# First tokens loaded in halves ahead of the weights, and an experts' stage on split operands

## The edit

In both projection stages the identity gets a semaphore of its own, the first 1024 tokens are loaded in two halves, one on GpSimd's queue and one on SyncE's queue behind the identity and ahead of the weights, and the first transposes wait only for these; the wait for the weights stands behind them. The transposes of a following batch are numbered to suit.

In the experts' stage both layers multiply split operands: each operand is written as a high part (a cast to float32r) and a low part (operand minus high part), and each product becomes three: high x high, high x low, low x high (`PARTS`). ScalarE makes all high parts (first weights, slot features, second weights, hidden features in four pairs), VectorE the low parts of weights and slot features, GpSimd the low parts of the hidden features, between its gathers of tile j+2 and its wait for the result of tile j. Hidden features and split weights have one buffer each, no longer two. The second layer loops over hidden blocks outside and over the two slot halves inside, with a bank for each half. The inversion of the places uses two sets of columns, not three, and `places` and its input lie in memory of other tensors.

```diff
@@ -200,8 +201,9 @@
                 pairs = [(w12, W["L1_w12"].rearrange("(c p) n -> p c n", p=P)), (wqkv, W["L1_wqkv"].rearrange("(c p) n -> p c n", p=P)),
                          (bqk, W["L1_bqk"]), (bv, W["L1_bv"].partition_broadcast(P)),
                          (scale16, W["L1_pscale"].partition_broadcast(P)), (jsign, W["jsign"])]
-            assert len(pairs) == NW - 1
-            sp.dma_start(ident[:, :], W["ident"]).then_inc(s_w, 16)
+            assert len(pairs) == NW
+            sp.dma_start(ident[:, :], W["ident"]).then_inc(s_ident, 16)
+            sp.dma_start(xin[:, TT // 2:TT, :], x_in[0].rearrange("(n p) d -> p n d", p=P)[:, TT // 2:TT, :]).then_inc(s_first[1], 16)
             for dst, src in pairs:
                 dst = dst[:, :, :] if len(dst.shape) == 3 else dst[:, :]
                 sp.dma_start(dst, src).then_inc(s_w, 16)
@@ -255,14 +257,14 @@
                     nc.gpsimd.tensor_tensor(out=nat[:, m + 1, c, n * BLK:(n + 1) * BLK], in0=full_piece(i),
                                             in1=nat[:, m, c, n * BLK:(n + 1) * BLK].bitcast(F32), op=ALU.subtract).then_inc(s_nat, 1)
-            load_tokens(0)
+            pool.dma_start(xin[:, 0:TT // 2, :], x_in[0].rearrange("(n p) d -> p n d", p=P)[:, 0:TT // 2, :]).then_inc(s_first[0], 16)
             nc.gpsimd.memset(values[:, :, :, :, 16:32], 0.0).then_inc(s_init, 1)
             pool.wait_ge(s_init, 1)
             nc.gpsimd.memset(values[:, :, :, :, 16:17], 1.0).then_inc(s_init, 1)
             with pool.Fori(0, NBATCH - 1) as b:
                 batch(b, b + 1)
             batch(NBATCH - 1, 0)
-            pool.wait_ge(s_xin, 16 * (NBATCH + 1))
+            pool.wait_ge(s_xin, 16 * NBATCH)
         @block.scalar
...
@@ -413,17 +415,20 @@
         @block.tensor
         def _(pe):
-            pe.wait_ge(s_w, 16 * NW)
-
-            def transpose_tokens(b):
-                pe.wait_ge(s_xin, b * 16 + 16)
+            def transpose_tokens(b, first=False):
+                if not first:
+                    pe.wait_ge(s_xin, b * 16 + 16)
                 for k in range(4):
+                    if first and k < 2:
+                        pe.wait_ge(s_first[k], 16)
                     for n in range(4):
                         t = 4 * (k % 2) + n
                         ins = nc.tensor.transpose(bank[:, 4 + k, n * P:(n + 1) * P], xin[:, t, (k // 2) * P:(k // 2 + 1) * P], ident[:, :])
                     ins.then_inc(s_tr, 1)
-            transpose_tokens(0)
+            pe.wait_ge(s_ident, 16)
+            transpose_tokens(0, True)
+            pe.wait_ge(s_w, 16 * NW)
             with pe.Fori(0, NBATCH) as b:
                 pe.wait_ge(s_te, b * 4 + 4)
...
@@ -447,7 +452,7 @@
                         else:
                             pe.wait_ge(s_pd, b * NPJ_DVE + n4)
                     if layer == 1 and kind == "lines" and i0 == i1 == 0:
-                        transpose_tokens(b + 1)
+                        transpose_tokens(b)
                     dst = bank[:, r % 4, :]
...
@@ -1373,8 +1378,8 @@
         x = S.sb("x", [P, NTILE, D])
         xn = S.sb("xn", [P, NTILE, D])
         xT = [S.sb(f"xT{i}", [P, DC, T]) for i in range(2)]
+        NPAIR = FC // 2
         bounds = S.sb("bounds", [P, NSUB + 1]); lanes = S.sb("lanes", [P, P]); lane = S.sb("lane", [P, 1]); spare = S.sb("spare", [P, NSUB]); tile_no = S.sb("tile_no", [P, NTILE])
-        places = S.sb("places", [P, 3, NTILE, NSUB], BF16)
         high_part = S.sb("high_part", [P, NTILE]); low_part = S.sb("low_part", [P, NTILE])
         token_f = S.sb("token_f", [P, NSUB]); free_f = S.sb("free_f", [P, NSUB]); target_f = S.sb("target_f", [P, NSUB])
         source = S.sb("source", [P, NSUB], I32); target = S.sb("target", [P, NSUB], I32)
...
         b2 = [S.sb(f"b2_{i}", [P, D]) for i in range(2)]
         xs = [S.sb(f"xs{i}", [P, SUB, D]) for i in range(2)]
-        xsT = [S.sb(f"xsT{i}", [P, DC, TS]) for i in range(2)]
-        hid = [S.sb(f"hid{i}", [P, FC, TS]) for i in range(2)]
+        xsT = S.sb("xsT", [P, DC, TS]); xsTp = [S.sb(f"xsTp{i}", [P, 2, DC, TS], F32R) for i in range(2)]
+        hid = S.sb("hid", [P, FC, TS]); hidp = S.sb("hidp", [P, 2, FC, TS], F32R)
+        w1p = S.sb("w1p", [P, 2, DC, FF], F32R); w2p = S.sb("w2p", [P, 2, FC, D], F32R)
         ys = [S.sb(f"ys{i}", [P, SUB, D]) for i in range(2)]
         bank = S.ps("bank", [P, 8, BLK])
+        in_half = xT[1][:, 1, :].bitcast(BF16)[:, 0:NTILE * NSUB].rearrange("p (t s) -> p t s", s=NSUB)
+        places = hid[:, :, :].rearrange("p f t -> p (f t)").bitcast(BF16)[:, 0:2 * NTILE * NSUB].rearrange("p (k t s) -> p k t s", k=2, s=NSUB)
         NC = 12
         TURNS = (NSLOT - 2) // 2
...
@@ -1470,11 +1480,13 @@
             def tile(j, turn, i, following, second):
                 if second:
                     e = expert_of(j + 2)
+                    hold(sp, s_w1l, j + 1, s_passed)
                     sp.wait_ge(s_ra, 4 * j + 4)
                     hold(sp, s_rv, 4 * j + 4, s_passed)
                     load_first(e, i)
-                hold(sp, s_ys, j + 1, s_passed)
+                hold(sp, s_ys, j + 2, s_passed)
                 if second:
+                    hold(sp, s_w2l, j + 1, s_passed)
                     load_second(e, i)
...
@@ -1492,8 +1504,9 @@
         @block.gpsimd
         def _(pool):
+            pool.sem_inc(s_hl, NPAIR)
             pool.wait_ge(s_place, 1)
-            nc.gpsimd.tensor_tensor(out=places[:, 1, :, :], in0=places[:, 0, :, :], in1=tile_no[:, :].unsqueeze(2).broadcast_to([P, NTILE, NSUB]),
+            nc.gpsimd.tensor_tensor(out=places[:, 0, :, :], in0=in_half[:, :, :], in1=tile_no[:, :].unsqueeze(2).broadcast_to([P, NTILE, NSUB]),
                                     op=ALU.mult).then_inc(s_wide, 1)
...
@@ -1514,7 +1527,11 @@
                 if j + 2 < NSLOT:
                     pool.wait_ge(s_t, j + 1)
                     load_slots(j + 2)
-                pool.wait_ge(s_ys, j + 1)
+                for n in range(NPAIR):
+                    f = slice(2 * n, 2 * n + 2)
+                    pool.wait_ge(s_hh, NPAIR * j + n + 1)
+                    nc.gpsimd.tensor_tensor(out=hidp[:, 1, f, :], in0=hid[:, f, :], in1=hidp[:, 0, f, :].bitcast(F32), op=ALU.subtract).then_inc(s_hl, 1)
+                pool.wait_ge(s_ys, j + 2)
                 for n in range(SUB):
                     nc.gpsimd.indirect_dma_start(out=result_d[:, :], out_offset=bass.IndirectOffsetOnAxis(ap=target[:, SUB * j + n:SUB * j + n + 1], axis=0),
...
@@ -1532,15 +1549,45 @@
             act.wait_ge(s_best, 1)
             nc.scalar.activation(alpha[:, :], best[:, :], ACT.Sigmoid).then_inc(s_alpha, 1)
             act.wait_ge(s_place, 1)
-            nc.scalar.activation(places[:, 2, :, :], places[:, 0, :, :], ACT.Identity, scale=lane[:, 0:1]).then_inc(s_lanes, 1)
+            nc.scalar.activation(places[:, 1, :, :], in_half[:, :, :], ACT.Identity, scale=lane[:, 0:1]).then_inc(s_lanes, 1)
+
+            def high_first(j, turn, i):
+                act.wait_ge(s_w1[i], 16 * turn + 16)
+                nc.scalar.copy(w1p[:, 0, :, :], w1[i][:, :, :]).then_inc(s_w1h, 1)
+
+            def high_second(j, turn, i, first=False):
+
+                act.wait_ge(s_w2[i], 32 * turn + 32)
+                if first is False:
+                    act.wait_ge(s_o, SUB * j)
+                nc.scalar.copy(w2p[:, 0, :, :], w2[i][:, :, :]).then_inc(s_w2h, 1)
+
+            def high_hidden(j, n):
+                act.wait_ge(s_ra if n < 2 else s_rv, 4 * j + 2 * (n % 2) + 2)
+                nc.scalar.copy(hidp[:, 0, 2 * n:2 * n + 2, :], hid[:, 2 * n:2 * n + 2, :]).then_inc(s_hh, 1)
             def tile(j, turn, i, following, second):
                 act.wait_ge(s_sm[i], 16 * turn + 16)
+                act.wait_ge(s_hl, NPAIR * j + NPAIR)
                 for f in range(FC // 2):
                     if f % 2 == 0:
                         act.wait_ge(s_h, 4 * j + f // 2 + 1)
-                    nc.scalar.activation(hid[i][:, f, :], hidden_bank(f), ACT.Relu, bias=small[i][:, f:f + 1]).then_inc(s_ra, 1)
-
+                    nc.scalar.activation(hid[:, f, :], hidden_bank(f), ACT.Relu, bias=small[i][:, f:f + 1]).then_inc(s_ra, 1)
+                    if f == 2:
+                        high_hidden(j, 0)
+                high_hidden(j, 1)
+                high_hidden(j, 2)
+                high_hidden(j, 3)
+                if following:
+                    high_first(j + 1, turn + i, 1 - i)
+                    act.wait_ge(s_xg, j + 2)
+                    nc.scalar.copy(xsTp[1 - i][:, 0, :, :], xsT[:, :, :]).then_inc(s_xh, 1)
+                    high_second(j + 1, turn + i, 1 - i)
+
+            high_first(0, 0, 0)
+            act.wait_ge(s_xg, 1)
+            nc.scalar.copy(xsTp[0][:, 0, :, :], xsT[:, :, :]).then_inc(s_xh, 1)
+            high_second(0, 0, 0, True)
             slot_tiles(act, tile)
             for gr in range(NGR):
...
@@ -1639,7 +1686,7 @@
```

(75 more changed lines are left out.)

## The program it belongs to

```python
# L1_ffn: E, D, F = 8, 256, 1024; x has 4096 tokens of 256 features
aff = x @ centroids.T
assign = argmax(aff, axis=1)                  # one expert for each token
for e in range(8):
    h = layernorm(xs, ln_g[e], ln_b[e])
    h = relu(h @ w1[e].T + b1[e])
    ye = xs + h @ w2[e].T + b2[e]
    y = y + where(es == e, ye, 0)             # es: expert of the sorted token
alpha = sigmoid(aff of the own expert)
out = alpha * y + (1 - alpha) * xs            # back in the tokens' order
```

## Baseline

| | before |
|---|---|
| median of 3 runs | 2295.39 us (2295.26 to 2300.92) |
| profiled execution | 2299.98 us, span 2298.4 us |
| mean granted TensorE clock | 0.890 |
| TensorE matmuls busy | 1851.9 us (81%) |
| VectorE / ScalarE / GpSimd busy | 1267.1 / 971.3 / 502.5 us |
| experts, first layer (L1760), 736 matmuls | 164.8 us busy, 1.2 us idle before them |
| experts, second layer (L1771), 736 matmuls | 162.7 us busy, 0.0 us idle before them |
| first transposes of a projection stage (L423) | 58.5 us idle before them, 45.4 of it until the load of jsign |

### Its profile

The page is one execution under the profiler, slowest core; times in us unless marked ns, Lnnn a source line. Parts: engine busy times, 40 slices in busy tenths (PEclk is TensorE's granted clock), DMA queues, the critical chain, the costliest instruction groups (busy, mean ns, idle before and its releaser), DMA issues. The chain is left out here.

```text
span 2298.4 us, 29243 instructions
## 1 busy us (share of the span) xinstructions
PE 1851.9 (81%) x10402; PEld 1237.6 (54%) x10402; DVE 1267.1 (55%) x2136; ACT 971.3 (42%) x2058; POOL 502.5 (22%) x475
## 2 busy tenths in 40 slices
PE   6837999999999148558747999999999467999990
PEld 3414555565554137435524555555554266888880
DVE  3547777766763485534465776766674253222225
ACT  2312766766667034333303666656566211111111
POOL 2330001001010167523310211313123202222220
PEclk9856999999999668888957999999999757999995
DMA  5886332332410423456793443433340235555544
GB/s 178 252 200 120 75 66 55 86 85 54 104 31 20 135 73 110 129 176 212 231 187 79 86 84 70 104 78 84 84 88 20 69 104 177 195 195 192 192 149 151
DMA packets 159363, 274.74 MB, mean 120 GB/s; under 512 B 18896, under 2 KB 97008, under 8 KB 159248
## 3 DMA queue, kind: packets, MB, share of 16 engines
q1 hardware_dynamic: 143328, 234.29, 38.0%
q0 software_dynamic: 10208, 30.94, 4.1%
q10 hardware_dynamic: 5712, 8.00, 1.7%
HBM read 180.62 MB, written 89.93 MB: 118 GB/s over the span
## 5 line engine op out<-in xcount | busy, mean ns | idle before, releaser
L779 ACT ACTIVATE at_probs<-at_bank 128x512 f32<-128x512 f32 (+3 forms) x1536 | 694.9, 493 | 473.6 <-PE at_bank L935 453.5
L824 DVE TENSOR_REDUCE at_mx<-at_bank 128x2 f32<-128x1024 f32 (+3 forms) x640 | 695.5, 1115 | 244.9 <-PE at_bank L895 152.4
L935 PE MATMUL at_bank<-at_qst,at_kst 128*128 128x512 f32 (+3 forms) x1536 | 528.0, 392 | 39.5 <-DMA at_qst<-at_sh 26.1
L895 PE MATMUL at_bank<-at_kst,at_qst 126*128 126x512 f32 (+3 forms) x1536 | 422.6, 374 | 89.3 <-DMA at_qst<-at_page 35.0
L935 PEld LDWEIGHTS at_bank<-at_qst,at_kst 128*128 128x128 f32 x1536 | 271.3, 190 | 316.2 <-ACT at_probs L779 254.0
L895 PEld LDWEIGHTS at_bank<-at_kst,at_qst 126*128 126x128 f32 x1536 | 265.7, 201 | 152.8 <-issue 66.3
L950 PE MATMUL at_bank<-at_probs,at_vaug 128*32 128x512 f32 (+3 forms) x3072 | 328.8, 500 | 0.7
L732 POOL TENSOR_SCALAR at_xr<-at_xr,at_mv,at_rstd 128x256 f32<-128x256 f32 x64 | 77.1, 1217 | 590.0 <-DVE at_rstd L812 590.0
L746 POOL TENSOR_SCALAR_AFFINE_SELECT at_probs<-at_probs 128x512 f32<-128x512 f32 x128 | 81.2, 634 | 499.8 <-ACT at_probs L779 499.8
L1760 PE MATMUL moe_bank<-moe_xsT,moe_w 128*128 128x256 f32 x736 | 164.8, 383 | 1.2 <-DVE moe_xsT L1670 1.2
L1542 ACT ACTIVATE moe_hid<-moe_bank,moe_small 128x256 f32<-128x256 f32 x92 | 38.5, 470 | 299.4 <-PE moe_bank L1760 299.4
(11 more groups left out here) (200 smaller groups left out, 1868.0 us busy)
## 6 DMA issues: line engine op xcount, KB each, us to landing
moe_w<-e_w1T SPq DMA_DIRECT2D x23, 1024.0 KB, 5.0
moe_w<-e_w2T SPq DMA_DIRECT2D x23, 1024.0 KB, 5.6
qk_parts<-pj_nat SPq DMA_DIRECT2D x64, 256.0 KB
v_parts<-pj_values SPq DMA_DIRECT2D x8, 2048.0 KB, 8.9
at_qst<-qk_parts SPq DMA_DIRECT2D x64, 256.0 KB
at_kst<-qk_parts SPq DMA_DIRECT2D x64, 256.0 KB
qk_parts<-pj_nat SPq DMA_DIRECT2D x32, 512.0 KB, 5.6
at_vaug<-v_parts SPq DMA_DIRECT2D x26, 512.0 KB, 6.5
```

The costliest lines, as they stand in the source:

```text
L779: nc.scalar.activation(probs[:, s % 3, j, off:], bank[:, e % 3, off:], ACT.Exp, scale=SCALE).then_inc(s_ex, 1)
L824: nc.vector.tensor_reduce(out=into, in_=src[:, :, 0:nj * w].rearrange("p b (n w) -> p b n w", n=nj), axis=AX.X, op=ALU.max).then_inc(s_rd, 1)
L895: ins = nc.tensor.matmul(dst[:, par, a * w:a * w + w], qst[G % NBUF][0:RMAX, j, qt * P:(qt + 1) * P], kst[G % NBUF][0:RMAX, j, c * BLK:c * ...
L935: nc.tensor.matmul(bank[:, e % 3, off:], kst[G % NBUF][:, j, kt * P:(kt + 1) * P], qst[G % NBUF][:, j, qb * BLK + off:(qb + 1) * BLK], sta ...
```

## On the chip

New time over old: 1.0635, so slower.

| | before | after |
|---|---|---|
| median, 4 runs each | 2297.22 us (2295.26 to 2300.92) | 2444.74 us (2438.25 to 2446.57) |
| profiled execution, span | 2298.4 us | 2442.2 us |
| mean granted TensorE clock | 0.890 | 0.863 |
| start of the first scatter of a result (experts) | 1934.4 us | 1925.9 us |
| mean tile, over the 22 that follow | 14.23 us | 21.15 us |

The kernel is slower by a ratio of 1.0635 (95% interval 1.061 to 1.0661). The two traces put it into one place: 8.5 us are gained ahead of the first scatter of the experts' stage, 22 tiles x 6.92 us = 152.2 us are lost in its loop, and the end is as long as before; together 143.8 us, the difference of the spans. The 21.15 us are a mean: from the second interval to the twentieth the tiles take 22.3, 21.5 and 21.1 us in turn, 21.6 us in the mean, and the last two intervals, in which no gather is left to do, 16.9 and 15.5 us.

What follows compares the result with a forecast made beforehand. A GpSimd loop from scatter to scatter was to replace TensorE as the experts' bound: 18.0 us plus 1.3 for the lower clock, 19.3 a tile. Over 22 tiles +110 us, projections -8, from 2295: 2397 us, range 2350 to 2430.

Steps and rivals of the forecast that it cites:

- a tile of 19.3 us: Experts' stage: one tile from scatter to scatter, 18.0 us plus about 1.3 us for the lower clock; 5.0 more than before.
- A loop through GpSimd takes the lead over TensorE: Experts' stage: subtractions behind gathers that wait for landed scatters make a scatter-to-scatter loop, 18.0 us; TensorE idles about 6 us.
- ScalarE's and VectorE's work: Experts' stage: some 9 us each a tile, by a rough estimate from tile widths, fitting inside the loop.
- Scatters and landing, 7.4 us: Experts' tile loop: two scatters take 2.3 us and their landing 5.1 us.
- Two gathers, 2.3 us: Experts' tile loop: two gathers on GpSimd after the landing take 2.3 us, a duration from the kernel before.
- Second layer at 5.8 us plus 1.3 us for the lower clock: Experts' tile: the second layer's 48 matmuls take 5.8 us; part runs at the lower clock after idling, about 1.3 us more.
- The sum: Experts' tile 19.3 us, 5.0 more than before, +110 us over 22 tiles; whole kernel 2295 + 110 - 8, about 2397 us.
- the other terms: Rest of the experts' tile loop: scatters 2.3, landing 5.1, first subtraction 1.3, its handovers 0.3, bias with handovers 0.9 us.
- The projection stages, -8 us: Both projection stages: first transposes and copies move in front of the weights' landing, about -4 us each, -8 in all.

## Looking back

### Why the prediction missed the size

The forecast was 2397 us, in a range of 2350 to 2430, out of a tile of 19.3 us; measured were 2444.74 us and a mean tile of 21.15 us. Its mechanism came true, and two terms of its tile were too small: the second gather, which VectorE's new subtraction stretches, and the second layer at a partly lower clock.

The main cause of the outcome is where GpSimd's four new subtractions stand: behind the gathers, which wait until the scatters of the previous tile have landed. Before, TensorE bounded the experts' tile at 14.23 us, and GpSimd's scatters, landing and gathers ran beside it. With the subtractions behind them, they and the second layer became one loop from scatter to scatter, and a tile took 21.15 us; over 22 tiles that is 152 us, and 144 us is the difference of the whole. With the same subtractions moved ahead of the wait for the scatters, and nothing else changed, the kernel took 2273.5 us in place of 2444.74, less than the 2301.66 us that the kernel before took beside it.

Point by point:

- **A loop through GpSimd takes the lead over TensorE.** Right. TensorE's wait ahead of the second layers went from 0.0 to 155.6 us, ended by GpSimd's subtractions. ScalarE's and VectorE's work (8.7 and 8.8 us in one tile, forecast some 9 each) did fit inside the tile; with the subtractions moved it fitted a tile of 13.8 us.
- **Scatters and landing, 7.4 us.** Right: 7.28 us in the tile looked at. The second scatter's instruction grew from 1.0 to 3.1 us, but its data landed no later, and with VectorE's subtraction of the second weights cut to a strip (the rest of that low part left out) it was back at 1.0 us and the time stayed at 2445.63 us.
- **Two gathers, 2.3 us.** This step failed. They took 4.3 us in the tile looked at: the second of them 3.00 us in place of 0.98, and 2.6 to 3.0 us in 19 of the 23 tiles. The 0.98 us came from the kernel before, where VectorE had no long subtraction of two SBUF operands in this stage. Now it has one of 2.29 us on the first weights, just when the gather is issued. With that subtraction cut to a strip (the rest of that low part left out), the gather took 0.97 us and the kernel 2418.04 us. By the Trainium skill, page "SBUF — State Buffer", section "SBUF: two separate sides", VectorE and GpSimd share a pair of ports that one of them holds for a whole instruction; a VectorE instruction with two SBUF inputs is among the cases, against a GpSimd instruction that reads SBUF. The trace agrees: the gather, which reads its row numbers from SBUF (moe_source), ended 0.84 to 0.86 us after VectorE's subtraction in every tile of the loop. The same section of the Trainium skill tells of DMAs from GpSimd's queue that appear blocked beside another kind of VectorE instruction, one in a two-port mode, because their descriptors cannot be written. No run here shows a late transfer: the data of the scatter, whose instruction was as long, landed at the same 6.0 us.
- **Second layer at 5.8 us plus 1.3 us for the lower clock.** The mechanism was right and the size too small, so this term failed as well: 7.8 us in the mean, 0.7 us more than forecast. With the wait filled by matmuls the layer took 6.0 us at a granted clock of 1.00, so 0.2 us of it lie in the 5.8 us, and the lower clock cost 1.8 us, not 1.3. The 1.3 us rested on a single group of matmuls behind an idle time of 4.60 us, which took 5.46 us where the same 32 take 3.84 us at the upper clock, 1.6 us more. Here the wait was forecast at 6 us and is 7.45 us; the layer took 8.67, 7.85 and 7.41 us in three successive tiles, at a granted clock of 0.65, 0.73 and 0.79 (between the levels of 1.2 and 2.4 GHz). The Trainium skill, page "TensorE: Matmul & The Clock Gate", section "HAM oscillation — how this bites in real kernels", describes a loop whose waits for data bring the lower clock back in every round; the trace agrees, with the three granted clocks above.
- **The sum.** Forecast for the tile: 19.3 us, +5.0. Measured: 21.15 us, +6.9. In the middle tiles, 21.6 us, the second gather has some 1.8 us of the gap of 2.3 us and the second layer 0.9 us; the other terms were 0.4 us too large together. The last two intervals, which have no gather (16.9 and 15.5 us), bring the mean down to 21.15 us. 22 x 1.9 us is the 42 us by which the loop was undersized, and that put the time 15 us above the range. The two causes overlap in what they give back: with the gather short again the tile got only 1.1 us shorter in the mean, as the second layers behind the shorter wait got slower.
- **The projection stages, -8 us.** The number is near, and that is in part luck: alone they made the kernel some 11 us faster (ratio 0.9951, 0.9932 to 0.997), and the changed kernel gained 8.5 us ahead of its loop of tiles. But the term that was put down, an earlier start, does not give that. The first projections started 5.1 and 6.8 us earlier, more than the 4 us each; part was lost again, as the first projection of layer 0 then took 6.20 us in place of 3.70, and the experts' stage began at 1828.3 us with the change and 1827.9 without. In six traces with the new projections it began at 1822.4 to 1828.3 us. The 8.5 us came from the routing, whose matmuls ran at either clock: from the stage's first load to the sort it took 60.1 us before at a granted clock of 0.55, 50.8 with the change at 0.70, and 59.9 at 0.55 in another trace of the same routing. With one trace of the kernel before it stays open how much of the 11 us belongs to the change.

The forecast of a slower kernel, and of its cause, held; the number did not, as one duration was carried over from a kernel in which the neighbouring engine was quiet, and as the price of the lower clock was set from a shorter wait.

### What to carry to other kernels

Work given to an engine that also issues DMAs joins whatever waits stand ahead of it in that engine's stream: put compute that others wait for ahead of the waits for landed data, here worth 171 us with not one instruction less. When a loop is added up from durations, ask for each GpSimd term what VectorE will be doing at that moment, and whether the data or only the instruction is late. And where TensorE idles in every round of a loop, look at the granted clock behind the gap: here the gaps took 155.6 us, and the slower matmuls behind them another 41.5 us.

### What the runs showed of the hardware

- A GpSimd indirect DMA of 0.98 us took 2.6 to 3.1 us in nearly every tile while VectorE ran a subtraction of 128x2048 fp32 on two SBUF operands (2.29 us); it ended 0.84 to 0.87 us after it. With the subtraction cut to 128x64 it took 0.97 us.
- A scatter so lengthened did not land later: 5.97 us from its start to the next gather with the long instruction, 6.23 us with the short one, 6.06 us in the kernel before.
- VectorE's subtraction of the first weights took 2.29 us with only a gather's instruction beside it, and 3.66 us where GpSimd's subtractions ran beside its first 1.5 us. That these were the reason is not shown by a run of its own.
- 56 extra matmuls a tile made the kernel 35 us faster: with the wait filled the second layers ran at a granted clock of 1.00, 6.0 us each in place of 7.8.
- One and the same routing, 50.3 to 51.1 us in four traces, took 59.9 us in a fifth; in the stretch from 1840 to 1875 us the granted clock was 0.70 in each of the four and 0.55 in the fifth.
